# A third bank for the row scores; transpositions moved into the bank of the weighted values

**Profile.** One profiled execution on the slowest core, in us unless ns is written; L12 is line 12 of the kernel. 1 busy time (PEld: TensorE's weight loads), 2 busy tenths in 40 slices (PEclk: granted clock), 3 DMA queues, 4 the chain that ended last, 5 costly groups with the idle time before them and its releaser, 6 DMA issues.

```text
span 599.0 us, 15436 instructions
## 1 busy us (share of the span) xinstructions
PE 495.2 (83%) x5650; PEld 298.3 (50%) x5650; DVE 375.3 (63%) x1049; ACT 299.0 (50%) x525; POOL 239.7 (40%) x376
## 2 busy tenths in 40 slices
PE   7587448778798898889788988898989897899795
PEld 4476236354445454455445543555456453555454
DVE  5545434686737686688567785777587763867322
ACT  3222401364655456656375557555765573556621
POOL 2534641554434255526353635454444330310211
PEclk9699759678977799899898989899999997999999
DMA  4200260053006201530045003700170045000000
GB/s 126 69 19 0 66 141 1 19 134 66 14 19 141 54 25 36 130 65 25 12 94 127 25 1 89 140 25 2 51 161 2 3 95 116 3 25 4 2 23 19
DMA packets 40777, 32.50 MB, mean 54 GB/s; under 512 B 7157, under 2 KB 39414, under 8 KB 40702
## 3 DMA queue, kind: packets, MB, share of 16 engines
q1 hardware_dynamic: 38398, 30.76, 22.3%
q10 hardware_dynamic: 2304, 0.73, 0.5%
HBM read 19.43 MB, written 11.56 MB: 52 GB/s over the span
## 4 chain that ended last, share of the span: by engine, by line
PE 49%; DVE 26%; issue 11%; POOL 5%; ACT 4%; SPq 2%; DMA 1%; DVEq 1%; POOLq 0%; ACTq 0%
PE row_bank L795 9%; PE pv_bank L823 9%; DVE row_max L1062 7%; PE col_bank L810 6%; DVE stats L946 4%; DVE x_hat L957 4%; PE front L745 4%; PE pv_bank L753 3%; PE end L745 3%; POOL rstd L462 2%; PE front L739 2%; SPq L320 2%; PE end L913 2%; PE front L903 2%; PE front L907 2%
## 5 line engine op out<-in xcount | busy, mean ns | idle before, releaser
L1062 DVE TENSOR_REDUCE row_max<-row_bank 128x1 f32<-128x384 f32 (+3 forms) x448 | 183.5, 453 | 130.4 <-PE row_bank L783 130.0
L662 ACT ACTIVATE probs<-col_bank 128x512 f32<-128x512 f32 x288 | 167.3, 594 | 112.6 <-PE col_bank L783 109.2
L795 PE MATMUL row_bank<-k_stack,q_stack 96*64 96x512 bf16 (+7 forms) x1024 | 121.6, 310 | 38.6 <-DVE row_max L1062 32.4
L810 PE MATMUL col_bank<-q_stack,k_stack 102*64 102x512 bf16 (+7 forms) x1024 | 116.4, 299 | 8.8 <-DMA q_stack<-max_rows 5.6
L795 PEld LDWEIGHTS row_bank<-k_stack,q_stack 96*64 96x64 bf16 x1024 | 42.0, 113 | 117.4 <-DVE row_max L1062 69.9
L823 PE MATMUL pv_bank<-probs,v_aug 128*32 128x512 f32 (+7 forms) x1024 | 81.6, 426 | 0.0
L783 PE MATMUL row_bank<-mask_row,identb 128*64 128x128 bf16 (+1 forms) x576 | 65.0, 222 | 0.0
L783 PE MATMUL col_bank<-mask_col,identb 128*64 128x128 bf16 (+1 forms) x576 | 64.5, 221 | 0.0
L810 PEld LDWEIGHTS col_bank<-q_stack,k_stack 102*64 102x64 bf16 x1024 | 47.5, 115 | 21.9 <-ACT probs L662 7.3
L753 PE MATMUL pv_bank<-mask_row,identb 128*128 128x256 bf16 x334 | 43.4, 293 | 3.7 <-POOL max_wide L450 3.0
L823 PEld LDWEIGHTS pv_bank<-probs,v_aug 128*32 128x32 f32 x1024 | 25.3, 110 | 33.4 <-issue 25.8
(11 more groups left out here) (152 smaller groups left out, 748.1 us busy)
## 6 DMA issues: line engine op xcount, KB each, us to landing
k_stack<-k_parts SPq DMA_DIRECT2D x16, 384.0 KB
q_parts<-qk_part SPq DMA_DIRECT2D x8, 384.0 KB, 2.6
q_stack<-q_parts SPq DMA_DIRECT2D x16, 192.0 KB
k_parts<-qk_part SPq DMA_DIRECT2D x8, 384.0 KB, 3.7
mod<-mod_rows SPq DMA_DIRECT2D x8, 320.0 KB, 3.3
x_in<-in_L_attn_x SPq DMA_DIRECT2D x8, 256.0 KB, 2.8
q_stack<-q_parts SPq DMA_DIRECT2D x16, 128.0 KB
k_parts<-qk_part SPq DMA_DIRECT2D x8, 256.0 KB, 4.6
```

The source lines that it names most:

```text
L662: nc.scalar.activation(probs[:, g % 2, k], col_bank[(g + k) % 2][:, :], ACT.Exp)\
L795: pe.matmul(dst[HP * half:HP * (half + 1), c0:c0 + size], q_stack[0:KA, q, t, HP * i:HP * (i + 1)], k_stack[0:KA, q, 2 * t + half, 0:size] ...
L810: pe.matmul(dst[HP * half:HP * (half + 1), c0:c0 + size], k_stack[0:KB, q, 2 * t + half, HP * i:HP * (i + 1)], q_stack[0:KB, q, t, HP * i: ...
L1062: op = nc.vector.tensor_reduce(dst[:, pair, i:i + 1], src[:, c0:c0 + HP * (i + 1)], AX_X, ALU.max)
```

**Starting point.**

| | us |
|---|---|
| median of 3 runs | 603.15 (602.33 to 605.15) |
| the profiled execution | 600.83 |
| its span | 599.0 |
| TensorE matmul busy | 495.2 (83%) |
| TensorE weight load busy | 298.3 (50%) |
| VectorE busy | 375.3 (63%) |
| ScalarE busy | 299.0 (50%) |
| GpSimd busy | 239.7 (40%) |

**Reference program.**

```python
sim = jnp.einsum('bhid,bhjd->bhij', q, k) / math.sqrt(hd)
causal_mask = jnp.triu(jnp.ones((n, n), dtype=bool), k=1)
sim = jnp.where(causal_mask, neg, sim)
sim_max = jnp.max(sim, axis=-1, keepdims=True)
exp_sim = jnp.exp(sim - sim_max)
denom = jnp.sum(exp_sim, axis=-1, keepdims=True) + jnp.exp(denom_bias)
attn = exp_sim / denom
out = jnp.einsum('bhij,bhjd->bhid', attn, v)
```

**Patch.** The bank for transpositions becomes the third row bank. Maxima and heads are transposed in the bank of the weighted values instead, with the waits that this needs: the first burst of a half waits for the division of the half before and for the copy of the latest maxima; the maxima of an odd group wait for the copy of the heads. The maxima are transposed in the fourth slot of an even group and the fifth of an odd one (counted from 0) instead of the third. Column scores, weighted values and their transposition come two slots later; the attention's output projection keeps its slot.

```diff
-T_COL = T_ROW + 2 * SLOTS
+T_COL = T_ROW + 2 * SLOTS + 2
 T_PV = T_COL + SLOTS
 T_TURN = T_PV + SLOTS + 2
 T_OC = T_TURN + 2 * SLOTS + 5
-T_X3 = T_OC + 7
+T_X3 = T_OC + 5
...
-        row_bank = [bank(f"row_bank{n}") for n in range(2)]
+        row_bank = [bank(f"row_bank{n}") for n in range(3)]
...
-        turn = bank("turn")
-        turn_b = turn[:, :].bitcast(BF16)
+        turn_b = pv_bank[:, :].bitcast(BF16)
...
+        def max_turn_at(T):
+
+            g, k = group_at(T, T_MAX)
+            return g if g is not None and k == 4 + g % 2 else None
...
@@ TensorE, row_unit
-                pe.wait_ge(s["row_read"], floor0(NU * G + k - 1))
-                dst = row_bank[(g + k) % 2]
+                pe.wait_ge(s["row_read"], floor0(NU * G + k - 2))
+                dst = row_bank[k % 3]
@@ TensorE, weigh
                 if burst == 0:
-                    pe.wait_ge(s["o_copied"], 2 * b + h)
+                    pe.wait_ge(s["o_norm"], 2 * b + h)
+                    n = NG * b + 2 * h + 3
+                    pe.wait_ge(s["max_copied"], min(n, NG * NB) if isinstance(n, int) else n)
@@ TensorE, stage
-                g, k = group_at(T, T_MAX)
-                if k == 3:
+                g = max_turn_at(T)
+                if g is not None:
                     G = NG * b + g
-                    pe.wait_ge(s["o_norm"], floor0(2 * b + g // 2 - 1))
+                    if g % 2 == 0:
+                        pe.wait_ge(s["o_norm"], floor0(2 * b + g // 2 - 1))
+                    else:
+                        pe.wait_ge(s["o_copied"], 2 * b + g // 2)
                     pe.wait_ge(s["max_split"], G + 1)
...
                     n = NG * b + 2 * h + 4
                     pe.wait_ge(s["max_copied"], min(n, NG * NB) if isinstance(n, int) else n)
-                    pe.wait_ge(s["o_norm"], 2 * b + h)
                     pe.wait_ge(s["o_copied"], 2 * b + h + 1)
-                    turn4(tiles(o_heads[:, :]), turn, "turn_ready")
+                    turn4(tiles(o_heads[:, :]), pv_bank, "turn_ready")
@@ VectorE, stage
-                    src, dst = row_bank[(g + k) % 2], row_max[:, g % 2]
+                    src, dst = row_bank[k % 3], row_max[:, g % 2]
...
-                    heads = turn[:, :].rearrange("p (t h c) -> p t h c", t=NT, c=16)
+                    heads = pv_bank[:, :].rearrange("p (t h c) -> p t h c", t=NT, c=16)
```

More of the change, by code:

```diff
@@ L772, in _ @@
             pe.matmul(pv_bank[:, 0:2 * S], w_turned[:, :], w_xdt[:, :], start=True, stop=True)
-            pe.matmul(turn[0:2 * S, 0:1], w_xdt[:, :], b_uzg[0:2 * S, :],
+            pe.matmul(row_bank[2][0:2 * S, 0:1], w_xdt[:, :], b_uzg[0:2 * S, :],
                       start=True, stop=True).then_inc(s["w_fold_ps"], 1)
@@ L1025, in _ @@
             nc.vector.tensor_copy(w_in_sb[:, 0:2 * S], pv_bank[:, 0:2 * S]).then_inc(s["w_scaled"], 1)
-            nc.vector.tensor_scalar(b_xdt[0:S, :], turn[0:S, 0:1], b_xdt[0:S, :], None, ALU.add)\
+            nc.vector.tensor_scalar(b_xdt[0:S, :], row_bank[2][0:S, 0:1], b_xdt[0:S, :], None, ALU.add)\
                 .then_inc(s["w_scaled"], 1)
-            nc.vector.tensor_scalar(b_xdt[S:2 * S, :], turn[S:2 * S, 0:1], b_xdt[S:2 * S, :], 0.5, ALU.add,
+            nc.vector.tensor_scalar(b_xdt[S:2 * S, :], row_bank[2][S:2 * S, 0:1], b_xdt[S:2 * S, :], 0.5, ALU.add,
                                     ALU.mult).then_inc(s["w_scaled"], 1)
```

**Outcome.** Run time went down by 2.7%.

The changed kernel takes 582.9 us (median of 4 runs, 581.73 to 585.32) against 602.74 us for the kernel before (4 runs); the ratio is 0.9725, with a 95% interval of 0.9679 to 0.9772 (the two medians alone would give 0.967). The profiled execution took 581.73 us, its span is 579.9 us and TensorE's mean granted clock 0.943 (0.916 before).

What follows compares the result with a forecast made beforehand. The prediction took TensorE's ordered stream, stopped mostly by waits for VectorE's row maxima, to bound the kernel from about 100 to 550 us. Its terms, 11 + 2 - 3 = 10 us less, gave 593 us, between 584 and 604.

Steps and rivals of the forecast that it cites:

- TensorE's ordered stream bounds the kernel and its largest avoidable wait is for the row maxima: From about 100 to 550 us TensorE's ordered stream bounds; it waits mostly for row maxima, 37.8 us in all.
- The example: At 324.78 us VectorE runs aggregation, then six reductions (2.79 us), between two row units; TensorE stands for 1.27 us.
- A third bank dissolves most single waits, about 70% comes back as other waits, some 11 us stay: Row units: TensorE goes one more unit ahead, most single waits vanish; 30% counted as saved, some 11 us.
- the sum: Third bank 11 us plus later columns 2 us minus shared bank 3 us: 10 us less, 593 us.
- Later columns give more time to the rows of the maxima: 2 us: Column scores two slots later leave more time for the rows of the maxima (5.6 us of waits): 2 us saved.
- The shared bank costs 3 us, some 0.1 us in each of 32 groups: First weighted values wait for the maxima's copy, odd maxima transpositions for the heads' copy: 3 us added.
- 593 us, between 584 and 604: Forecast time of the whole changed kernel, 10 us less than before, with its expected range.
- The strongest way to the other side: Shared bank ties TensorE to ScalarE, 0.4 us per group and at heads' transpositions; VectorE's lag sets pace: about 610 us.

**Why the change makes the kernel faster, and where the prediction was right and wrong.**

**The main cause.** TensorE may now be one row unit further ahead of VectorE, and the transposition of the maxima, which follows in TensorE's order, stands late enough for GpSimd to have its input ready. Both are needed, and what they gain shows as a higher clock of TensorE, 0.943 of full speed instead of 0.916, and not as less idle time. With the row units put back in two banks and everything else as changed the kernel took 605.3 us instead of 582.9; with three banks and only the transposition of the even groups' maxima moved from slot 4 to slot 2 it took 602.4 us, as TensorE stood 30 us in front of it for GpSimd; the later columns alone, in the kernel before, gave 603.8 us, no gain. With the column slots back and both transpositions early, three banks took 606.3 us. The kernel before had this transposition in slot 3. With three banks that slot was run for the odd groups only, together with the early even ones (the 606.3 us): six of them waited 1.5 to 2.5 us each for GpSimd. For the even groups slot 3 was not run, so that slot 4 is needed there is argued and not shown. The columns' two slots matter as room: with the old spacing an even group's transposition can't stand in slot 4, as the shared bank then already collects weighted values. How much that spacing is worth with three banks apart from this can't be told from these runs.

**How the gain is made up.** TensorE's waits on the row maxima fell from 37.8 to 14.1 us and the one on the rows of the maxima from 5.6 to 1.0 us, but its idle time stayed at 104 us: 15.6 us came back as a wait for the copy of the heads and 17 us as a longer wait for VectorE's normalised rows. What fell is the busy time of the same 5650 matmuls, by 19.6 us, which is the whole difference of the spans (19.1 us), with the mean granted clock up from 0.916 to 0.943. In the kernel before, for example, a wait of 1.58 us with shorter ones close before it (TensorE busy 0.48 and 0.00 us in 352 to 354 us) was followed by a clock of 0.50, which is 1.2 GHz, for 3.5 us. In all the clock fell to half nine times between 180 and 550 us before the change, and once, at 285.7 us, after it. The idle time in that part is about the same (46.2 and 48.1 us of gaps between matmuls), but in shorter pieces: gaps of 1.5 us or more went from 8 to 3. That the clock is a cause and not an echo was shown by adding 240 dummy matmuls, whose results nothing reads, into the idle bank of the two-bank version, just before its waits: 605.3 us became 595.0 us, with the clock up from 0.916 to 0.963. They gained it mostly before 150 us, where the third bank gains only 4.6 us, so this does not say how much of the 22 us between two and three banks comes through the clock. The busy time is the better measure of that: 16.3 of the 20.6 us between the profiled executions are longer busy time of the same matmuls. The Trainium skill, "TensorE: Matmul & The Clock Gate", Part 1, says that the clock has two levels, that activity holds it at the upper one, and that idle time sends it back. This case's trace agrees on the levels, 1.00 and 0.50, and on the direction; but a wait of 1.53 us after the change, with none in the 5 us before it, left the clock at 1.00.

**Point by point.**

- *TensorE's ordered stream bounds the kernel and its largest avoidable wait is for the row maxima.* Right. 37.8 us of waits fell to 14.1. The example was read loosely: the six reductions of 2.79 us are the row maxima themselves, and TensorE's wait of 1.27 us ended at 325.86, long before the last of them. The other work between two units was VectorE's statistics and aggregation, 0.86 and 0.38 us.
- *A third bank dissolves most single waits, about 70% comes back as other waits, some 11 us stay.* Right in kind, wrong in size and in nature. More than 70% came back: all of it, in idle time. And the gain was still larger than 11 us, since the sum left out the clock. The failed step is to price a wait by its own length only. The low clock that followed it was in the trace before already, 0.94 to 0.97 in the stretches from 200 us on, and wasn't used; the same matmuls then took 19.6 us less.
- *Later columns give more time to the rows of the maxima: 2 us.* Wrong. That wait went from 5.6 to 0.6 us with the later columns alone, and the kernel was not faster (ratio 1.0043, 1.001 to 1.0077). Other waits grew, as that for ScalarE's exponentials from 3.0 to 6.0 us and that for the last maxima of a group from 5.4 to 8.4 us.
- *The shared bank costs 3 us, some 0.1 us in each of 32 groups.* Probably too small. With ScalarE's copy moved ahead of its exponential the wait fell by 6 of its 15.6 us and the time by about 3 us, which is not clear of the noise. With two row banks, the version with the shared bank and the moved maxima took 1.0139 times the kernel before, and that with the later columns alone 1.0043 times: about 6 us between them (2 to 10 by the intervals). It was also put at the wrong place in part: the price stands in front of the odd transposition (15.6 us in 15 waits of about 1 us), not at the first burst of weighted values.
- *Nothing was said on the slot of the transposition of the maxima*, and in slot 2 in place of 4 for the even groups the whole gain is gone (602.4 us). The diff showed it moved from slot 3 to 4 or 5. A step that lets an engine run ahead had to be followed to the next thing in that engine's order: this transposition, with GpSimd's splitting behind three operations of its own of about 1 us each.
- *593 us, between 584 and 604.* Faster, as forecast, but by 2.75% (16.6 us of 603.15) and not by 10 us. The ratio on the time before gives 586.6 us, inside the range; the median measured, 582.9 us, is 1.1 us below its lower end. Two errors of opposite sign, a direct gain that vanished and a gain through the clock that was not counted, made the sum look better than its steps were.
- *The strongest way to the other side*, TensorE tied to ScalarE by the shared bank at 610 us, did not come about. Versions with the third bank that end slower exist, at 602 and 606 us, but through GpSimd's splitting.

**What to carry to other kernels.**

One more buffer moves the wait to the next item in the producer's order; follow that order to it, see whether its input will be there, and move it if not, or the buffer may buy nothing. Price TensorE's waits by the slow clock after them as well as by their own length: here total idle time stayed the same (103.8 and 104.3 us) and the kernel was 3% faster, with the idle time in shorter pieces. Where a wait can't be removed, a few dummy matmuls in a spare bank in front of it are worth a trial.

**What was unexpected of the hardware.**

TensorE dropped to half clock for 3.5 us after a single wait of 1.58 us with two shorter ones (0.86 and 0.32 us) in the five microseconds before it, while a wait of 1.53 us with none in the 5 us before it left the clock alone. The runs of one and the same kernel scatter with it: of the kernel before, runs of 595.2, 599.7 and 603.6 us had mean granted clocks of 0.930, 0.919 and 0.910. The five runs of the two-bank version with 240 added matmuls, at clocks of 0.957 to 0.963, lie between 594.7 and 596.5 us.
